# Moving the five early output blocks of an adapter and expert kernel behind the last weight unit

**Trace summary.** How to read it: one execution, slowest core, us unless ns; L and a number is a source line. 1 busy time by engine, 2 the same in 40 slices (tenths; PEclk the granted TensorE clock), 3 DMA queues, 4 the chain that set the end, 5 groups by cost and what they waited for, 6 DMA issues and landing times.

```text
span 160.9 us, 3283 instructions
## 1 busy us (share of the span) xinstructions
PE 150.5 (94%) x1263; PEld 104.0 (65%) x1263; DVE 108.5 (67%) x216; ACT 89.3 (55%) x166; POOL 24.4 (15%) x46
## 2 busy tenths in 40 slices
PE   6989999986989999999989999999999998999991
PEld 6556666654645676477646765667666765788880
DVE  3031111146965599699869994979939995999872
ACT  0000374926796689569956867709675688830000
POOL 4000000002000025004420360300201010133410
PEclk9999999999999999999999999999999999999998
DMA  4999999999999999999999969992185003229876
GB/s 116 391 428 424 418 376 425 422 422 422 424 413 420 424 415 395 411 424 420 363 409 422 426 279 308 331 421 118 14 275 234 6 0 154 107 105 398 355 318 262
DMA packets 9375, 51.86 MB, mean 322 GB/s; under 512 B 1168, under 2 KB 1552, under 8 KB 4368
## 3 DMA queue, kind: packets, MB, share of 16 engines
q1 hardware_dynamic: 8208, 48.44, 75.2%
q10 hardware_dynamic: 1152, 3.21, 5.2%
HBM read 43.26 MB, written 8.39 MB: 321 GB/s over the span
## 4 chain that ended last, share of the span: by engine, by line
PE 63%; DMA 16%; ACT 9%; issue 6%; DVE 3%; SPq 1%; DVEq 0%; ACTq 0%
DMA W_sb<-W_dram 16%; PE ps_X L683 15%; PE ps_Z L683 9%; PE ps_W L683 9%; PE ps_Y L683 8%; PE ps_F L798 8%; ACT M_sb L268 5%; PE ps_B L757 4%; PE ps_L L769 2%; PE ps_B L798 2%; PE ps_Y L798 2%; PE ps_X L798 2%; PE ps_L L798 2%; ACT GT L425 2%; ACT M_sb L261 2%
## 5 line engine op out<-in xcount | busy, mean ns | idle before, releaser
L585 DVE TENSOR_TENSOR W_sb<-W_sb 128x2048 f32<-128x2048 f32 x24 | 55.2, 2300 | 8.8 <-DMA W_sb<-W_dram 4.0
L261 ACT COPY M_sb<-C_sb 32x512 f32<-32x512 f32 x60 | 37.0, 616 | 14.4 <-DVE C_sb L619 7.1
L268 ACT COPY M_sb<-C_sb 16x512 f32<-16x512 f32 x60 | 37.0, 616 | 0.9
L683 PE MATMUL ps_X<-W_sb,S 128*64 128x256 f32 x192 | 23.1, 382 | 0.8 <-ACT U_sb L411 0.8
L683 PE MATMUL ps_X<-W_sb,A_T 128*64 128x256 f32 x160 | 21.7, 387 | 0.3 <-DMA A_T<-A_dram 0.3
L683 PE MATMUL ps_W<-W_sb,A_T 128*64 128x256 f32 x160 | 21.3, 383 | 0.6 <-ACT P_sb L411 0.6
L683 PE MATMUL ps_Y<-W_sb,A_T 128*64 128x256 f32 x160 | 21.2, 380 | 0.5 <-DMA W_sb<-W_dram 0.5
L379 POOL COPY M_now<-M_sb 128x512 f32 x16 | 11.6, 726 | 52.3 <-PE ps_F L798 33.0
L683 PEld LDWEIGHTS ps_X<-W_sb,S 128*64 128x64 f32 x192 | 13.3, 137 | 8.5 <-ACT U_sb L411 1.2
L683 PEld LDWEIGHTS ps_W<-W_sb,A_T 128*64 128x64 f32 x160 | 11.2, 137 | 7.7 <-issue 2.9
L683 PEld LDWEIGHTS ps_X<-W_sb,A_T 128*64 128x64 f32 x160 | 12.1, 139 | 5.9 <-issue 0.8
(11 more groups left out here) (92 smaller groups left out, 140.3 us busy)
## 6 DMA issues: line engine op xcount, KB each, us to landing
W_sb<-W_dram SPq DMA_DIRECT2D x31, 1024.0 KB, 13.6
x_keep<-x_dram SPq DMA_DIRECT2D x8, 1024.0 KB, 12.7
out_dram<-x_keep SPq DMA_DIRECT2D x10, 512.0 KB, 3.8
out_dram<-x_keep ACTq DMA_DIRECT2D x5, 512.0 KB, 5.3
W_sb<-W_dram SPq DMA_DIRECT2D x2, 256.0 KB, 4.2
W_sb<-W_dram SPq DMA_DIRECT2D x1, 512.0 KB, 5.5
B_sb<-B_dram SPq DMA_DIRECT2D x1, 512.0 KB, 20.1
A_T<-A_dram ACTq DMA_DIRECT2D x2, 160.0 KB, 4.4
```

What stands on the lines that cost most here:

```text
L261: last = copy(*rows_from(1 - odd, u, ah, j))
L268: last = copy(*first_rows_from(odd, u, ah, j))
L585: nc.vector.tensor_tensor(out, a, b, ALU.subtract).then_inc(W_sums, 1)
L683: return nc.tensor.matmul(acc[e * T:(e + 1) * T, 0:N], lhs[:, e:e + FOUR, :].rearrange("p a r -> p (a r)"), W_sb[buffer_of[u, q]][:, k, e, ...
```

**Timings so far.**

| | before |
|---|---|
| median of three runs | 163.77 us |
| the profiled execution: time, span | 162.64 us, 160.9 us |
| PE busy, share of the span | 150.5 us, 94% |
| VectorE, ScalarE, GpSimd busy | 67%, 55%, 15% |
| PE busy in 84 to 105 us (unit 5) | 20.81 of 21.00 us |
| PE busy in 105 to 123 us (unit 6) | 17.86 of 18.00 us |
| PE busy in 123 to 138 us (unit 7) | 14.40 of 15.00 us |
| the eleven finals outside, start and end on PE in the chain | 138.18 to 157.39 us |

**Reference program.**

```python
# x: 8 x 256 x 1024;  A, B: 8 adapters of rank 16;  gate_w: 1024 x 8;  expert_w: 8 x 1024 x 1024
Bx  = einsum('bni,bri->bnr', x, B[ids])
h   = einsum('bnr,bor->bno', Bx, A[ids])               # adapter output
logits = h @ gate_w
top_vals, top_idx = top_k(logits, 2)
w_e = sum over k of softmax(top_vals)[k] * one_hot(top_idx[k])
out = x + sum over e of w_e[..., e] * (h @ expert_w[e])
```

**Modification.** The table of finals inside units 5 to 7 is gone. All sixteen finals are multiplied, added and stored behind unit 7. Their banks now go around in turns of four pairs from final 0 on (before, the five inside all used the pair ps_F). All whole stores but the last are issued by SyncE; ScalarE issues only the second half of the last one.

```diff
     finals = [(b, 0) for b in range(NB)] + [(b, 1) for b in range(NB)]
-    window_final = {(5, "mid"): 0, (5, "end"): 1, (6, "mid"): 2, (6, "end"): 3, (7, "mid"): 4}
-    INSIDE = len(window_final)
-    OUTSIDE = list(range(INSIDE, 2 * NB))
...
-        final_banks = [ps_F] * INSIDE
         turn = [[ps_B, ps_L], ps_F, [ps_X, ps_Y], [ps_Z, ps_W]]
-        final_banks += [turn[i % 4] for i in range(len(OUTSIDE))]
+        final_banks = [turn[f % 4] for f in range(len(finals))]
...  # SyncE
-            for f in OUTSIDE[:-1]:
+            for f in range(len(finals) - 1):
                 sp.wait_ge(F_added, 2 * f + 2)
                 store(sp, f)
...  # ScalarE
-                store_final(u - 1, "end")
                 copy_chain(u, "P7")
                 if sums_duo(u) is not None:
                     exps(sums_duo(u))
                 copy_chain(u, "U4")
-                store_final(u, "mid")
...  # VectorE
                 sum_T4(u)
-                add_window(u, "mid")
...
-                add_window(u, "end")
                 if u < LAST:
                     part_C21(u)
...
-            for f in OUTSIDE:
+            for f in range(len(finals)):
                 add(f)
...  # TensorE
-                window(u, "mid")
                 product_P6(u)
                 product_P7(u)
                 product_P5(u)
                 if BxT_duo(u) is not None:
                     for d in range(DUO):
                         BxT_product(BxT_duo(u) + d)
-                window(u, "end")
                 product_P4(u)
-            for f in OUTSIDE:
+            for f in range(len(finals)):
                 final(f)
```

More of the change, by code:

```diff
@@ L322, in _ @@
                     load_W(u, q)
-            for f in OUTSIDE[:-1]:
+            for f in range(len(finals) - 1):
                 sp.wait_ge(F_added, 2 * f + 2)
                 store(sp, f)
-            sp.wait_ge(F_added, 2 * OUTSIDE[-1] + 1)
-            store(sp, OUTSIDE[-1], 0, CB // 2)
+            sp.wait_ge(F_added, 2 * (len(finals) - 1) + 1)
+            store(sp, (len(finals) - 1), 0, CB // 2)
             sp.wait_ge(stored, (len(finals) + 1) * DMA)
@@ L425, in copy_GT @@
                 nc.scalar.copy(GT[:, b, :], ps_B[:, b % 2 * S:(b % 2 + 1) * S]).then_inc(GT_copied, 1)
[L427 to L431, removed]
             whole_rows(0, 0)
@@ L460, in _ @@
                 first_rows(LAST, ah)
-            act.wait_ge(F_added, 2 * OUTSIDE[-1] + 2)
-            store(act, OUTSIDE[-1], CB // 2, CB)
+            act.wait_ge(F_added, 2 * (len(finals) - 1) + 2)
+            store(act, (len(finals) - 1), CB // 2, CB)
         @block.vector
@@ L572, in add @@
                     nc.vector.tensor_tensor(v, v, final_banks[f][j][:], ALU.add).then_inc(F_added, 1)
-            def add_window(u, window):
-                if (u, window) in window_final:
-                    add(window_final[u, window])
             def W_of(u, q):
@@ L827, in AG_spread @@
                                  AG_own[:].rearrange("p a e -> p (a e)"), start=True, stop=True).then_inc(spread_done, 1)
-            def window(u, name):
-                if (u, name) in window_final:
-                    final(window_final[u, name])
             pe.wait_ge(A_landed[0], DMA)
```

**Forecast.** The prediction took TensorE to bound the tail, with ScalarE close behind in units 5 to 7: 8.65 us added less 3.3 + 1.7 + 0.4 = 5.4 us is 3.2 us on 163.77 us. It predicted 166.9 us, 8 in 10 between 165.0 and 168.4.

**Effect.** The kernel now needs 1.4% more time.

With all sixteen finals behind unit 7 the kernel takes 165.58 us (median of four runs, 165.50 to 165.83); the kernel before took 163.34 us in four runs of the same comparison. The ratio is 1.0141 (95% interval 1.0091 to 1.0192): slower by 1.4%. Some executions of these kernels take about 1.3 us longer than the others, two of these four of the kernel before and none of the four of the changed kernel; the profiled executions, neither of them of the longer kind, took 162.64 and 165.54 us, 2.90 us (1.8%) apart, with spans of 160.9 and 163.7 us.

What follows compares the result with a forecast made beforehand.

Steps and rivals of the forecast that it cites:

- its starting point: The time of the kernel before, 163.77 us, to which the prediction added its net loss.
- the forecast loss of 3.2 us: Whole kernel: 8.65 us added behind unit 7 less 5.4 us given back in units 5 to 7, 3.2 us slower.
- five finals add 8.65 us to the tail: Behind unit 7: sixteen finals instead of eleven, at 1.73 us of TensorE each, lengthen the tail by 8.65 us.
- a final ahead of P6: Units 5 to 7: removing the "mid" final gives back at most ScalarE's wait, 1.38 + 1.38 + 0.53 = 3.3 us of 5.2.
- the second final of unit 5, ahead of P4: Unit 5, "end" final: C12 is made well before unit 6's P3, so its 1.73 us comes back nearly whole, 1.7 us.
- the second final of unit 6, ahead of P4: Unit 6, "end" final: fills a hole, since unit 7's P3 follows sums that hang on ScalarE; gives back 0.4 us.
- TensorE will stand idle for about a microsecond: Units 6 and 7: TensorE stands idle for a microsecond or so where the finals were.
- The strongest way to the other side: Units 5 to 7: TensorE's busy time alone sets the pace, ScalarE's copies keep up, all 8.65 us return: 163.8 us.

**Why the prediction was right.**

The main cause: a final costs TensorE 1.73 us behind the last unit, but inside units 6 and 7 more than half of that time was idle time that TensorE has to spend waiting for ScalarE's copies. The three finals moved out of units 6 and 7 cost 3 x 1.73 = 5.19 us behind unit 7 and gave back 2.27 us, a loss of 2.92 us; the two moved out of unit 5 cost 3.46 us and gave back 3.41. In their place TensorE stands idle: its waits for ScalarE's copies and what hangs on them in units 6 and 7 are 0.98 + 0.98 + 0.45 + 1.61 = 4.02 us, where the kernel before had one of 0.60.

Moving all five finals out lengthened the tail by 8.63 us (27.86 - 19.23) and shortened units 5, 6 and 7 by 3.41 + 1.76 + 0.51 = 5.68 us. The other 2.95 us is the loss that the profiles show (160.9 to 163.7 us of span, with the changed kernel 0.17 us ahead when unit 5 starts). The time went from 163.34 to 165.58 us; the prediction was 166.9 us, between 165.0 and 168.4. It stood 1.3 us too high, mostly by its starting point and not by its sum: the forecast loss of 3.2 us was added to the median of 163.77 us, while the profiled execution whose rows gave the sum took 162.64 us. From there the sum gives 165.8 us, beside 165.54 in the profile.

- Forecast: five finals add 8.65 us to the tail. It took 8.63 us. The tail stayed bound by TensorE: VectorE's additions (0.69 us a half) began late, caught up, and from 142.06 us on each waited 0.17 or 0.18 us for its product, and the stores kept up (the span ends 2.8 us after the last addition in both kernels).
- Forecast: a final ahead of P6 gives back no more than ScalarE's wait for P6 before it copies U2, the chain copy of that product. The waits were 1.38, 1.38 and 0.53 us, and in the profile after all three are gone. What came back was 1.49 us in unit 5, 0.11 more than the wait, 1.36 us in unit 6 (the exponential now starts 12.85 us after P3 instead of 14.21) and 0.51 us in unit 7, where only this final of 1.73 us stood.
- Forecast: the second final of unit 5, ahead of P4, comes back nearly whole, 1.7 us. Unit 5 got 3.41 us shorter, against 1.38 + 1.7 = 3.1 us in the forecast. Without the final ahead of P6, the x B products started 1.49 us earlier relative to the start of the unit (12.42 us after P3 instead of 13.91); without the second final P4 followed them 1.93 us later instead of 3.85. The first difference, 1.49 us, is ScalarE's wait of 1.38 and 0.11 us beside it; the second, 1.92 us, is what this final took in the chain before, 0.19 more than one takes in the tail.
- Forecast: the second final of unit 6, ahead of P4, fills a hole and gives back 0.4 us. Unit 6 got 1.76 us shorter, against 1.38 + 0.4 = 1.78 in the forecast. The 0.4 us had no mechanism behind it when it was put down, so that it came out is luck. The profiles show one: VectorE's four products that make G took 1.31 us before and 0.90 after, 0.41 us less, as the last section tells.
- Forecast: TensorE will stand idle for about a microsecond in units 6 and 7 where the finals were. In unit 6 it waits 0.98 us for the copy of P7 and 0.98 us for the sum C12, which hangs on the exponential behind that copy; in unit 7 it waits 0.45 us for the copy of U2 and 1.61 us for the copy of P7, where it waited 0.60 us before. That is about 2 us in each unit, so the idle time was forecast in the right place but too small.
- The strongest way to the other side, that ScalarE keeps up and all 8.65 us come back, did not come about with ScalarE's work as it is. With eight of its row copies in each of units 6 and 7 cut from 512 to 32 columns the place no longer mattered: the kernel with all finals outside then took 161.69 us and the one with five inside 161.94 us.

That it is the place and not the number of finals was shown by moving parts alone. With only unit 5's two finals inside the profiled execution took 165.53 us, as slow as with none inside; with only three inside, in units 6 and 7, the kernel took 162.60 us beside 162.63 us of the kernel before. Both keep the banks of the kernel before and its stores by ScalarE, so the new banks and the stores by SyncE alone, which the change brought along, are not the cause.

The Trainium skill, "PSUM — Partial Sum Buffer", section "Engine vs sequencer instructions", says that the queues of ScalarE, VectorE and GpSimd are strictly first in, first out and that matmuls start in program order. The traces agree: GT, P7 and the exponential came only behind the four row copies (2.50 us) on ScalarE, though the routing and TensorE were waiting for them, and no final ran in the 1.61 us wait of unit 7: all stand behind P4 in TensorE's list, and the first started at 132.33 us, behind it.

The net loss, 3.2 us forecast, was 2.90 us between the profiled executions; the forecast's error is the 0.3 us of unit 5.

**What to carry to other kernels.**

An engine that is 94% busy may still be paced by another. Look for the one whose own waits on it are short, follow what hangs on its list behind that wait, and price a piece of work ahead of that wait by that slack: taken out, it gives back about the slack (here 1.49, 1.36 and 0.51 us for waits of 1.38, 1.38 and 0.53), while it costs its full time where it goes. Independent work belongs ahead of an instruction that would wait anyhow; here the three finals in units 6 and 7 carried the whole gain of standing inside, and the two in unit 5 carried none.

**What the runs showed of the hardware that was not expected.**

GpSimd's copy that stages M slows VectorE's products that make G. In unit 6 of the kernel before the four products took 1.31 us, with a staging copy of GpSimd inside their time; after, without one, 0.90 us. The kernel with three finals inside, in units 6 and 7 alone, had 1.31 us with the copy; the one with two finals inside, in unit 5 alone, had 0.90 us without. With five finals inside and ScalarE's row copies cut, the products were done before the staging copy began (at 120.62 us), and they took 0.90 us. The timeline before, then after:

```profile
120.46 1.31 DVE L561 TENSOR_TENSOR G<-Bx,w_e 128x128 f32<-128x128 f32 x4
...
120.73 0.69 POOL L379 COPY M_now<-M_sb 128x512 f32 x1 [6.16 <-PE ps_F L798]
```

```profile
115.52 0.90 DVE L549 TENSOR_TENSOR G<-Bx,w_e 128x128 f32<-128x128 f32 x4
```

The Trainium skill, "SBUF — State Buffer", section "Who interferes with whom", says that a VectorE instruction with two SBUF inputs contends with a GpSimd instruction that reads SBUF. These rows agree, 1.31 against 0.90 us: Bx and w_e lie in SBUF, and so does the M that GpSimd reads.

TensorE's granted clock fell after a wait of under 2 us. In the profile of the kernel with all finals outside and the row copies cut (this execution took 162.85 us, the median was 161.69) TensorE waited 1.79 us for weights at 37 us, and from 38 to 42 us ran for about three microseconds at 1.2 GHz, half of its full 2.4 GHz (the view by windows: window, its length, busy time of PE, PEld, VectorE, ScalarE and GpSimd, and last the granted clock as a share of 2.4 GHz, the DMA share and GB/s):

```profile
36.00:37.00 1.00, 0.00 (x0) 0.00 (x0) 1.00 (x1) 0.00 (x0) 0.00 (x0) 1.00 1.03 426
...
39.00:40.00 1.00, 1.00 (x8) 0.57 (x6) 0.00 (x0) 0.99 (x2) 0.21 (x2) 0.50 0.99 410
40.00:41.00 1.00, 1.00 (x8) 0.64 (x6) 0.73 (x1) 0.20 (x1) 0.00 (x0) 0.50 1.00 418
...
42.00:43.00 1.00, 1.00 (x12) 0.71 (x10) 0.68 (x2) 0.12 (x1) 0.00 (x0) 1.00 1.00 418
```

P3 of unit 2 took 2.70 us there, and 1.95 us in the kernel before, where the same wait, of 1.83 us, was followed by the full clock. Unit 5 of this profile begins at 86.44 us, 1.33 us later than in the changed kernel. What made the clock fall in one execution and not in the other stays open. The new waits of up to 1.61 us in units 6 and 7 of the changed kernel brought no fall: the granted clock is 1.00 in all three units.
